# Moving a layernorm's normalisation from VectorE to GpSimd, two pairs ahead, and taking out the barriers between phases

## Chip, cores and metric

The kernel runs on one core of a Trainium2 chip. The metric is the time of one execution on the device in microseconds (us), over all of its work: the loads of x and the weights, five phases, and the store. Lower is better.

## What is computed

The input x is 32 sequences of 256 tokens of 128 numbers in fp32, 8192 tokens. Four sublayers follow one another, each on a layernorm without gain or bias, each added to x:

```python
x = x + attn_a(layernorm(x))   # groups of 16 tokens attend within themselves, one head of 128
x = x + ffn(layernorm(x))
x = x + attn_b(layernorm(x))   # 16 heads of 8 over groups, with b_qkv, W_out, b_out
x = x + ffn(layernorm(x))

def layernorm(x): return (x - mean(x)) / sqrt(var(x) + 1e-5)     # over the last axis

# attn_a
q, k, v = xh @ Wq.T + bq, xh @ Wk.T + bk, xh @ Wv.T + bv        # xh: x as (b, 16, 16, 128)
out = softmax(q @ k.T) @ v
# attn_b
qkv = x @ W_qkv.T + b_qkv                                        # 384 numbers for each token
# ... softmax(q k / sqrt(8)) v, then W_out and b_out
```

`ffn` adds a gated MLP of 512 and a product-key layer that picks 8 of 2048 experts for each of 4 heads; it is not touched by the change.

## The kernel before

All of x stays in SBUF as `x_all`, 64 tiles of 128 tokens by 128 numbers. The two attentions and the q, k, v stage work on pairs of tiles, 32 pairs; the feed-forward works on single tiles. The five phases are `attn_a`, `ffn`, `qkv`, `attn_b` and `ffn`. The second attention is made of two of them: `qkv` writes q, k and v of all tokens through `qkv_sb` to a buffer in HBM (`qkv_scratch`), and `attn_b` loads them back as `rows`.

Each engine runs its own instruction stream, in order, and waits on semaphores that others raise (`wait_ge`, then `sem_inc` by -1 takes the token). VectorE (DVE) is `..._dve`, ScalarE `..._act`, TensorE `..._pe`, GpSimd `..._pool`, and SyncE (SP) issues the DMAs. The order within each stream is written out by hand. At the end of a phase every engine calls `end_phase`: it drains, raises `phase_end` and waits until all four have.

`run_pairs` calls `step(engine, k, p)` for k = -2 to 33, p being the parity that selects a buffer. The steps at both ends are unrolled and those in the middle are a hardware loop of two steps. In step k of `attn_a` and `qkv`, VectorE takes the statistics of pair k+2 (L327, L330) and GpSimd turns the variance into 1/sqrt(var + eps) (L351, L353). VectorE normalises pair k+1 into `h2` (L342), TensorE transposes it to `ps_sim` (L362) and ScalarE copies it to `h2_t` (L370). The rest of the step of `attn_a` is then, in each engine's order:

- TensorE: q and k of pair k, v of pair k, scores of k-1, the transpose of the probabilities of k-2, the transpose of the normalised pair k+1, and probabilities times v of k-2.
- VectorE: statistics, normalisation, masking of the scores of k-1 (L381) and their maximum (L384), the reciprocal of the sums of k-2 (L389), the bias of v of pair k (L393), and the addition to x of k-2 (L399).
- ScalarE: the biases of q and k (L411), the copy of the turned probabilities (L417), the copy of the turned h (L370), and the exponentials of k-1 (L423).

In `qkv` TensorE has the product of pair k and the transpose of k+1, VectorE adds the bias from PSUM to `qkv_sb` (L491), and SP stores each pair (L520). At the end of `qkv` GpSimd clears `q_pad` (L477), and at the start of `attn_b` VectorE clears `q_pad2` (L679), while SP loads the first rows; GpSimd splits these (L593 and after).

Of the kernel before, what the change touches and what calls it, by code (L numbers as in the profile page):

```python
# [5 lines left out]
ALU = mybir.AluOpType  # L6
# [6 lines left out]
P = 128  # L13
# [11 lines left out]
def build_program(nc, a, out, scratch_tok, phases):  # L25
    NT = a["x"].shape[1] // D
    with ExitStack() as ctx:
# [97 lines left out]
        q_pad = sb_attn("q_pad", [P, 2, 4, 4, 2, P], F16)  # L125
        q_pad2 = sb_attn("q_pad2", [P, 2, 4, 4, 2, P], F16)
# [87 lines left out]
        a_rstd = sem("a_rstd")  # L214
# [87 lines left out]
        def run_pairs(eng, step):  # L302
            for k in range(-2, 2):
                step(eng, k, k % 2)
            with eng.Fori(0, (NB - 4) // 2) as i:
                step(eng, i * 2 + 2, 0)
                step(eng, i * 2 + 3, 1)
            for k in range(NB - 2, NB + 2):
                step(eng, k, k % 2)
# [9 lines left out]
        def pair_stats_dve(dve, k, p, loading=False):  # L319
            if not is_pair(k, 2):  # L320
                return
            if loading:

                dve.wait_ge(x_ready, 1)
                dve.sem_inc(x_ready, -1)
            for half in range(2):
                dve.bn_stats(stats2[:, p, half, :], x2(k + 2, half))  # L327
            dve.drain()
            for half in range(2):
                i = dve.bn_aggr(mv2[:, p, half, :], stats2[:, p, half, :])  # L330
            i.then_inc(a_mv, 1)

        def pair_norm_dve(dve, k, p):
            if not is_pair(k, 1):
                return

            dve.wait_ge(a_rstd, 1)
            dve.sem_inc(a_rstd, -1)
            if not is_pair(k, 2):
                dve.drain()  # L340
            for half in range(2):
                i = dve.tensor_scalar(h2[:, 1 - p, half, :], x2(k + 1, half), mv2[:, 1 - p, half, 0:1],  # L342
                                      rstd2[:, 1 - p, half, 0:1], ALU.subtract, ALU.mult)
            i.then_inc(a_h, 1)

        def pair_norm_pool(pool, k, p):
            if not is_pair(k, 2):
                return
            pool.wait_ge(a_mv, 1)
            pool.sem_inc(a_mv, -1)  # L350
            pool.tensor_scalar(rstd2[:, p, :, 1], mv2[:, p, :, 1], EPS, None, ALU.add)  # L351
            pool.drain()
            pool.tensor_tensor(rstd2[:, p, :, 0], rstd2[:, p, :, 1], exponents[:, 0:1].to_broadcast([P, 2]),  # L353
                               ALU.pow).then_inc(a_rstd, 1)

        def pair_turn_pe(pe, k, p):
            if not is_pair(k, 1):
                return
            pe.wait_ge(a_h, 1)
            pe.sem_inc(a_h, -1)  # L360
            for half in range(2):
                i = pe.transpose(ps_sim[:, 0, half * P:half * P + P], h2[:, 1 - p, half, :], ident[:, :])  # L362
            i.then_inc(a_ht, 1)

        def pair_turn_act(eng, k, p):
            if not is_pair(k, 1):
                return
            eng.wait_ge(a_ht, 1)
            eng.sem_inc(a_ht, -1)
            eng.activation(h2_t[:, 1 - p, :], ps_sim[:, 0, 0:2 * P], ACT.Copy).then_inc(a_ht_copied, 1)  # L370


        def attn_a_dve(dve):
            def step(dve, k, p):
                pair_stats_dve(dve, k, p, loading=True)
                pair_norm_dve(dve, k, p)
# [98 lines left out]
        def qkv_pool(pool):  # L475
            run_pairs(pool, pair_norm_pool)
            pool.memset(q_pad[:, :, :, :, :, :].rearrange("p a u j s r -> p (a u j s r)").bitcast(F32), 0.0)  # L477


        def qkv_dve(dve):  # L480
            def step(dve, k, p):
                pair_stats_dve(dve, k, p)
                pair_norm_dve(dve, k, p)
                if is_pair(k):

                    dve.wait_ge(b_slot_free, 1)
                    dve.sem_inc(b_slot_free, -1)
                    for half in range(2):
                        dve.wait_ge(b_qkv, 1)
                        dve.sem_inc(b_qkv, -1)  # L490
                        dve.tensor_tensor(qkv_sb[:, p, half, :], ps_w[:, half, 0:3 * D], qkv_bias[:, :],  # L491
                                          ALU.add).then_inc(b_qkv_copied, 1)
                    dve.drain().then_inc(b_qkv_out, 1)
# [60 lines left out]
        def attn_b_sp(sp):  # L554
# [15 lines left out]
            def step(sp, k, p):  # L570
                if is_pair(k, 1):
                    pad(sp, p + 1, q_xt, q_pad, b_qt_copied, b_padded)
                if at(k, 0):
                    sp.wait_ge(b_cleared, 1)
# [52 lines left out]
        def attn_b_dve(dve):  # L627
# [51 lines left out]
            dve.memset(q_pad2[:, :, :, :, :, :].rearrange("p a u j s r -> p (a u j s r)").bitcast(F32), 0.0)  # L679
            dve.drain().then_inc(b_cleared, 1)  # L680
# [585 lines left out]
        def _(sp):  # L1266
# [25 lines left out]
            for n, ph in enumerate(phases):  # L1292
                if ph in engine_work["sp"]:
                    engine_work["sp"][ph](sp)
                    sp.wait_ge(phase_end, N_ENG * (n + 2))
            sp.wait_ge(phase_end, N_ENG * (len(phases) + 1))
# [4 lines left out]
        def _(pool):  # L1301
# [4 lines left out]
            for n, ph in enumerate(phases):  # L1306
# [4 lines left out]
                end_phase(pool, n + 2)  # L1311

        @block.vector
        def _(dve):
# [6 lines left out]
            dve.sem_inc(b_slot_free, 2)  # L1321
            dve.sem_inc(b_rows_free, 4)
# [27 lines left out]
            for n, ph in enumerate(phases):  # L1350
# [4 lines left out]
                end_phase(dve, n + 2)  # L1355

        @block.scalar
        def _(eng):
# [13 lines left out]
            for n, ph in enumerate(phases):  # L1372
# [4 lines left out]
                end_phase(eng, n + 2)  # L1377

        @block.tensor
        def _(pe):  # L1380
# [8 lines left out]
            for n, ph in enumerate(phases):  # L1389
# [4 lines left out]
                end_phase(pe, n + 2)  # L1394
# [49 lines left out]
```

## Time and profile before

| | us |
|---|---|
| runs of the kernel before: median of 3 | 2774.47 |
| their lowest and highest | 2774.01 and 2775.34 |
| the profiled execution's own time | 2769.48 |
| its span in the profile | 2767.7 |
| busy, PE / DVE / ACT / POOL | 2523.7 / 2221.6 / 1459.6 / 1663.9 |

The profile is one execution, recorded by the hardware. PE is TensorE's products and PEld its weight loads, DVE is VectorE, ACT ScalarE, POOL GpSimd. A name such as `PEq` or `DVEq` is that engine's sequencer, where waits are held; an idle time put down to it ended when the wait at that line was met. L12 is line 12 of the kernel. Matmuls are pipelined, so a span of PE is not PE at its peak.

### The profile page before, as it was taken

Reading aid. Unit: us, or ns where it says so; the run is one execution under the profiler, and the core shown is the slowest. Engines: PE = TensorE matmul, PEld = TensorE weight load, DVE = VectorE, ACT = ScalarE, POOL = GpSimd, SP = SyncE. Lnnn points to the kernel's source line nnn. Section 1 sums busy time; section 2 is a strip of 40 time slices with the busy share of each in tenths; the row PEclk is TensorE's granted clock in tenths of the full one; section 3 lists DMA queues with packets and bytes.
Section 4 is the critical chain, followed back from the end, with each engine's and each line's share of the span. In section 5 each row is a group of like instructions: output and inputs, shape, how many; then the busy total and the mean of one; then the engine's idle time right before and its main releaser. Section 6 shows DMA issues by size and latency. Waiting matters only on the chain. (4 is left out here: it accounts for less than half of the span.)

```text
span 2767.7 us, 87652 instructions
## 1 busy us (share of the span) xinstructions
PE 2523.7 (91%) x29840; PEld 2119.1 (77%) x29840; DVE 2221.6 (80%) x6508; ACT 1459.6 (53%) x2693; POOL 1663.9 (60%) x2374
## 2 busy tenths in 40 slices
PE   5769999999999998658999999979999999999997
PEld 4659999999999998325555555469999999999996
DVE  6768888888888887667777777568888888888885
ACT  4545555555555554116777777745555555555552
POOL 2247787778777786232222222167777877787774
PEclk9989999999999999889999999989999999999999
DMA  3000000000000000243333333100000000000002
GB/s 125 0 9 17 18 19 19 19 15 19 19 19 17 17 19 21 97 109 56 54 53 53 53 54 54 28 13 20 19 15 19 19 19 18 16 19 19 19 16 77
DMA packets 205554, 89.25 MB, mean 32 GB/s; under 512 B 145456, under 2 KB 187696, under 8 KB 204592
## 3 DMA queue, kind: packets, MB, share of 16 engines
q1 hardware_dynamic: 205488, 88.40, 14.4%
q8 instruction: 38, 0.62, 0.1%
q14 instruction: 28, 0.23, 0.0%
HBM read 21.24 MB, written 16.78 MB: 14 GB/s over the span
## 5 line engine op out<-in xcount | busy, mean ns | idle before, releaser
L270 PE MATMUL ps_g<-diag,onehot 128*128 128x64 f16 x8192 | 522.6, 246 | 25.3 <-PEq L1221 12.8
L270 PEld LDWEIGHTS ps_g<-diag,onehot 128*128 128x128 f16 x8192 | 477.4, 123 | 48.0 <-issue 45.8
L270 PE MATMUL ps_w<-h_parts,w_high 128*128 128x128 f16 x5120 | 485.4, 219 | 28.0 <-PEq L1197 28.0
L1123 ACT ACTIVATE act<-ps_w 128x512 f32<-128x512 f32 x640 | 380.3, 595 | 227.3 <-ACTq L1122 227.0
L270 PEld LDWEIGHTS ps_pv<-up_rows,hid 128*128 128x128 f32 x4096 | 477.0, 192 | 23.4 <-issue 5.9
L270 PE MATMUL ps_pv<-up_rows,hid 128*128 128x128 f32 x4096 | 478.4, 275 | 4.4 <-PEq L1231 4.1
L270 PE MATMUL ps_w<-h_parts,w_low 128*128 128x128 f16 x2560 | 456.9, 219 | 0.0
L637 DVE TENSOR_REDUCE row_max<-ps_sim 128x2 f32<-128x512 f32 x512 | 345.9, 690 | 131.8 <-DVEq L636 125.9
L270 PEld LDWEIGHTS ps_w<-h_parts,w_high 128*128 128x128 f16 x5120 | 393.7, 98 | 61.2 <-issue 49.4
L953 DVE TENSOR_TENSOR hid<-ps_g,act 128x512 f32<-128x512 f32 x512 | 341.0, 685 | 93.3 <-DVEq L948 93.2
L1156 ACT ACTIVATE w_parts_t<-weight_t 128x512 f16<-128x512 f32 x128 | 80.7, 630 | 622.7 <-ACTq L1155 622.7
L915 DVE TENSOR_TENSOR onehot<-key_no,y_pair_t 128x4096 f16<-128x4096 f16 x128 | 400.8, 3131 | 10.4
L1070 POOL TENSOR_TENSOR over<-score,best 128x512 f32<-128x512 f32 x128 | 402.5, 3144 | 0.0
L695 ACT ACTIVATE prob_b<-ps_w 128x512 f32<-128x512 f32 x512 | 300.4, 600 | 155.9 <-ACTq L694 154.6
L1084 POOL TENSOR_TENSOR w_parts_t<-weight_t,w_parts_t 128x512 f16<-128x512 f32 x128 | 148.0, 1156 | 230.0 <-POOLq L1083 225.6
L270 PEld LDWEIGHTS ps_w<-h_parts,w_low 128*128 128x128 f16 x2560 | 250.8, 98 | 0.0
L885 DVE MAX8 top<-ps_sim 128x8 f32<-128x128 f32 x1024 | 212.7, 282 | 14.6 <-DVEq L883 14.6
L270 PE MATMUL ps_w<-q_pad,k_xt 128*128 128x256 f16 x1024 | 196.5, 274 | 23.3 <-PEq L758 20.5
L270 PE MATMUL ps_sim<-k_xt,q_pad 128*128 128x256 f16 x1024 | 199.1, 278 | 11.5 <-PEq L746 10.9
L593 POOL MEMSET q_x<- 128x64 f16 x32 | 4.9, 152 | 330.9 <-POOLq L591 330.9
L1153 ACT ACT_TABLE_LOAD x128 | 164.2, 1283 | 32.7 <-ACTq L1152 32.7
L270 PE MATMUL ps_pv<-up_rows,hid_mlp 128*128 128x128 f32 x1024 | 178.3, 297 | 0.0
(134 smaller groups left out, 4768.8 us busy)
## 6 DMA issues: line engine op xcount, KB each, us to landing
diag<-w_parts_t SPq DMA_DIRECT2D x512, 64.0 KB, 2.0
q_pad<-q_xt SPq DMA_DIRECT2D x256, 64.0 KB, 2.1
qkv_scratch<-qkv_sb SPq DMA_DIRECT2D x32, 384.0 KB, 2.5
rows<-qkv_scratch SPq DMA_DIRECT2D x32, 384.0 KB, 4.5
x_all<-in_x SPq DMA_DIRECT2D x4, 1024.0 KB, 10.7
out_x<-x_all SPq DMA_DIRECT2D x1, 4096.0 KB, 11.1
w_full<-in_down_t SPq DMA_DIRECT2D x1, 1024.0 KB, 6.3
up_rows<-in_up_rows SPq DMA_DIRECT2D x1, 1024.0 KB, 14.1
```

The source lines that it names most:

```text
L270: return pe.matmul(o, l, r, start=start, stop=stop)
L593: pool.memset(q_x[:, p, :, :, NX:NX + 2], 0.0)
L637: dve.tensor_reduce(row_max[:, p % 2, :, hd], ps_sim[:, hd % 2, :].rearrange("p (s r) -> p s r", s=2), AX_X, ALU.max).then_inc(b_smax_free, 1)
L695: eng.activation(prob_b[:, hd % 8, :, :].rearrange("p s r -> p (s r)"), ps_w[:, hd % 2, :], ACT.Exp, scale=SCALE).then_inc(b_prob, 1)
L885: dve.max(top[:, l, :], ps_sim[:, l // 4, (l % 4) * KEYS:(l % 4 + 1) * KEYS])
L915: dve.tensor_tensor(onehot[:, p, :, :].rearrange("p g (k two) -> p g k two", two=2), key_no[:, :].rearrange("p (k two) -> p k two", two=2) ...
L953: dve.tensor_tensor(part(hid[:, :, :]), gb, part(act[:, p, 0:16, :]), ALU.mult).then_inc(g_free, 1)
L1070: pool.tensor_tensor(over[:, :, :, :], score[:, :, :, :], pairs(best[:, :, TOP - 1], False), ALU.subtract)
L1084: pool.tensor_tensor(w_parts_t[:, 1, :, :], weight_t[:, :, :], w_parts_t[:, 0, :, :], ALU.subtract).then_inc(lows_ready, 1)
L1123: return eng.activation(act[:, p, c:c + 4, :].rearrange("p c t -> p (c t)"), ps_w[:, b % 2, :], ACT.Silu)
L1153: eng.activation(shifted_e[:, :], shifted[:, :], ACT.Exp).then_inc(exps_ready, 1)
L1156: eng.activation(w_parts_t[:, 0, :, :], weight_t[:, :, :], ACT.Copy).then_inc(part_ready, 1)
```

## The change

- The two instructions with which VectorE normalised a pair (`pair_norm_dve`) are gone. GpSimd, which had the variances, now also subtracts the mean and multiplies by 1/sqrt(var + eps), each as one instruction over both tiles of a pair (128x256, fp32), with a drain between dependent ones.
- It does so one pair further ahead, and so do the others: in step k, VectorE takes the statistics of pair k+3, and GpSimd, TensorE's transpose and ScalarE's copy handle pair k+2. `run_pairs` begins at k = -3. The transposed pair goes to the `ps_sim` bank of its parity.
- Two semaphores guard the buffers and have two tokens each at the start. VectorE waits for `a_mv_free` before the statistics, which GpSimd gives when the subtraction is over. GpSimd waits for `a_h_free` before the subtraction, which ScalarE gives when the pair has been transposed.
- `end_phase` between phases is gone, on all engines and for SP; one remains ahead of the first phase and one behind the last.
- `q_pad` and `q_pad2` become two halves of one buffer, and GpSimd clears both at the end of `qkv`. VectorE's clearing is gone. SP waits for the clearing (`b_cleared`) ahead of its first padding DMA.

The diff, without the declarations of the semaphores and the same replacement of `end_phase` on VectorE, ScalarE and TensorE:

```diff
--- before.py
+++ after.py
@@
 
         ctx_raw = sb_attn("ctx_raw", [P, 4, 2 * P])
         rows = sb_attn("rows", [P, 4, 32, 24])
-        q_pad = sb_attn("q_pad", [P, 2, 4, 4, 2, P], F16)
-        q_pad2 = sb_attn("q_pad2", [P, 2, 4, 4, 2, P], F16)
+        q_pads = sb_attn("q_pads", [P, 2, 2, 4, 4, 2, P], F16)
+        q_pad, q_pad2 = q_pads[:, 0, :, :, :, :, :], q_pads[:, 1, :, :, :, :, :]
         first_memory = ExitStack()
 
         def sb_first(name, shape):
@@
 
 
         def run_pairs(eng, step):
-            for k in range(-2, 2):
+            for k in range(-3, 2):
                 step(eng, k, k % 2)
-            with eng.Fori(0, (NB - 4) // 2) as i:
+            with eng.Fori(0, (NB - 6) // 2) as i:
                 step(eng, i * 2 + 2, 0)
                 step(eng, i * 2 + 3, 1)
-            for k in range(NB - 2, NB + 2):
+            for k in range(NB - 4, NB + 2):
                 step(eng, k, k % 2)
 
         def is_pair(k, ahead=0):
@@
 
 
         def pair_stats_dve(dve, k, p, loading=False):
-            if not is_pair(k, 2):
+            if not is_pair(k, 3):
                 return
             if loading:
 
                 dve.wait_ge(x_ready, 1)
                 dve.sem_inc(x_ready, -1)
+
+            dve.wait_ge(a_mv_free, 1)
+            dve.sem_inc(a_mv_free, -1)
             for half in range(2):
-                dve.bn_stats(stats2[:, p, half, :], x2(k + 2, half))
+                dve.bn_stats(stats2[:, 1 - p, half, :], x2(k + 3, half))
             dve.drain()
             for half in range(2):
-                i = dve.bn_aggr(mv2[:, p, half, :], stats2[:, p, half, :])
+                i = dve.bn_aggr(mv2[:, 1 - p, half, :], stats2[:, 1 - p, half, :])
             i.then_inc(a_mv, 1)
-
-        def pair_norm_dve(dve, k, p):
-            if not is_pair(k, 1):
-                return
-
-            dve.wait_ge(a_rstd, 1)
-            dve.sem_inc(a_rstd, -1)
-            if not is_pair(k, 2):
-                dve.drain()
-            for half in range(2):
-                i = dve.tensor_scalar(h2[:, 1 - p, half, :], x2(k + 1, half), mv2[:, 1 - p, half, 0:1],
-                                      rstd2[:, 1 - p, half, 0:1], ALU.subtract, ALU.mult)
-            i.then_inc(a_h, 1)
 
         def pair_norm_pool(pool, k, p):
             if not is_pair(k, 2):
@@
             pool.sem_inc(a_mv, -1)
             pool.tensor_scalar(rstd2[:, p, :, 1], mv2[:, p, :, 1], EPS, None, ALU.add)
             pool.drain()
-            pool.tensor_tensor(rstd2[:, p, :, 0], rstd2[:, p, :, 1], exponents[:, 0:1].to_broadcast([P, 2]),
-                               ALU.pow).then_inc(a_rstd, 1)
+            pool.tensor_tensor(rstd2[:, p, :, 0], rstd2[:, p, :, 1], exponents[:, 0:1].to_broadcast([P, 2]), ALU.pow)
+            pool.drain()
+
+            pool.wait_ge(a_h_free, 1)
+            pool.sem_inc(a_h_free, -1)
+            pair = x[:, bass.ds((k + 2) * (2 * D), 2 * D)].rearrange("p (a d) -> p a d", a=2)
+            pool.tensor_tensor(h2[:, p, :, :], pair, mv2[:, p, :, 0:1].to_broadcast([P, 2, D]), ALU.subtract)
+            pool.drain().then_inc(a_mv_free, 1)
+            pool.tensor_tensor(h2[:, p, :, :], h2[:, p, :, :], rstd2[:, p, :, 0:1].to_broadcast([P, 2, D]),
+                               ALU.mult).then_inc(a_h, 1)
 
         def pair_turn_pe(pe, k, p):
-            if not is_pair(k, 1):
+            if not is_pair(k, 2):
                 return
             pe.wait_ge(a_h, 1)
             pe.sem_inc(a_h, -1)
             for half in range(2):
-                i = pe.transpose(ps_sim[:, 0, half * P:half * P + P], h2[:, 1 - p, half, :], ident[:, :])
+                i = pe.transpose(ps_sim[:, p, half * P:half * P + P], h2[:, p, half, :], ident[:, :])
             i.then_inc(a_ht, 1)
 
         def pair_turn_act(eng, k, p):
-            if not is_pair(k, 1):
+            if not is_pair(k, 2):
                 return
             eng.wait_ge(a_ht, 1)
             eng.sem_inc(a_ht, -1)
-            eng.activation(h2_t[:, 1 - p, :], ps_sim[:, 0, 0:2 * P], ACT.Copy).then_inc(a_ht_copied, 1)
+            eng.sem_inc(a_h_free, 1)
+            eng.activation(h2_t[:, p, :], ps_sim[:, p, 0:2 * P], ACT.Copy).then_inc(a_ht_copied, 1)
 
 
         def attn_a_dve(dve):
             def step(dve, k, p):
                 pair_stats_dve(dve, k, p, loading=True)
-                pair_norm_dve(dve, k, p)
                 if is_pair(k, -1):
 
                     dve.wait_ge(a_scores, 1)
@@
             run_pairs(pool, pair_norm_pool)
 
         def qkv_pool(pool):
+            pads = q_pads[:, :, :, :, :, :, :].rearrange("p n a u j s r -> p (n a u j s r)").bitcast(F32)
             run_pairs(pool, pair_norm_pool)
-            pool.memset(q_pad[:, :, :, :, :, :].rearrange("p a u j s r -> p (a u j s r)").bitcast(F32), 0.0)
+            pool.memset(pads, 0.0)
+            pool.drain().then_inc(b_cleared, 1)
 
 
         def qkv_dve(dve):
             def step(dve, k, p):
                 pair_stats_dve(dve, k, p)
-                pair_norm_dve(dve, k, p)
                 if is_pair(k):
 
                     dve.wait_ge(b_slot_free, 1)
@@
                     sp.dma_start(dst[s, p % 2, :, j, :, :], src[s, p % 2, :, :, :]).then_inc(padded, 16)
 
             def step(sp, k, p):
+                if at(k, -1):
+                    sp.wait_ge(b_cleared, 1)
                 if is_pair(k, 1):
                     pad(sp, p + 1, q_xt, q_pad, b_qt_copied, b_padded)
-                if at(k, 0):
-                    sp.wait_ge(b_cleared, 1)
                 if is_pair(k):
                     pad(sp, p, q_xt2, q_pad2, b_qt2_copied, b_padded2)
                 if is_pair(k, 3):
@@
                         add_x(dve, k - 1)
                     if s == 12 and is_pair(k, 3):
                         copy_qt(dve, p + 3)
-            dve.memset(q_pad2[:, :, :, :, :, :].rearrange("p a u j s r -> p (a u j s r)").bitcast(F32), 0.0)
-            dve.drain().then_inc(b_cleared, 1)
             run_batches(dve, step)
             dve.drain()
 
@@
             for n, ph in enumerate(phases):
                 if ph in engine_work["sp"]:
                     engine_work["sp"][ph](sp)
-                    sp.wait_ge(phase_end, N_ENG * (n + 2))
-            sp.wait_ge(phase_end, N_ENG * (len(phases) + 1))
+            sp.wait_ge(phase_end, N_ENG * 2)
             sp.dma_start(out, x[:, :]).then_inc(stored, 16)
             sp.wait_ge(stored, 16)
 
@@
 
                     pool.wait_ge(loaded_rest, 16 * n_rest)
                 engine_work["pool"].get(ph, lambda e: None)(pool)
-                end_phase(pool, n + 2)
+            end_phase(pool, 2)
 
         @block.vector
         def _(dve):
@@
             dve.sem_inc(out_free, 1)
             dve.sem_inc(g_free, 2)
             dve.sem_inc(b_slot_free, 2)
+            dve.sem_inc(a_mv_free, 2)
+            dve.sem_inc(a_h_free, 2)
             dve.sem_inc(b_rows_free, 4)
             dve.sem_inc(b_smax_free, 2)
             dve.sem_inc(b_qx_free, 4)
...
```

## Rows read from the trace of the kernel before

**Rows 1.** Windows of the middle of attention, then of q, k, v: us, busy (x instructions), clock, DMA

```profile
45.50:141.71 96.21, 75.44 (x480) 62.57 (x480) 76.50 (x290) 56.86 (x192) 22.78 (x49) 1.00 0.00 0
1138.00:1205.20 67.20, 44.22 (x144) 21.59 (x145) 54.85 (x194) 9.20 (x24) 22.99 (x49) 1.00 0.39 141
```

**Rows 2.** Timeline of one attention step: start us, us, engine, line, operation, [idle before]

```profile
48.34 0.61 PE L270 MATMUL ps_g<-qk_a 128*128 128x128 f32 x4
...
49.27 0.42 DVE L381 TENSOR_TENSOR masked<-ps_g,block_mask 128x256 f32<-128x256 f32 x1
...
49.38 0.71 POOL L353 TENSOR_TENSOR rstd<-rstd,exponents 128x2 f32<-128x2 f32 x1
...
49.76 0.42 DVE L384 TENSOR_REDUCE neg_row<-masked 128x2 f32<-128x256 f32 x1
...
50.65 0.17 DVE L389 RECIPROCAL prob_inv<-prob_sum 128x2 f32<-128x2 f32 x1 [0.47 <-DVEq L388]
...
50.72 1.10 PE L270 MATMUL ps_w<-h_t,qk_t 128*128 128x256 f32 x4 [0.21 <-PEq L436]
...
51.00 0.19 ACT L423 ACTIVATION_READ_ACCUMULATOR prob<-masked,neg_row 128x1 f32 x1
...
52.10 0.61 PE L270 MATMUL ps_g<-qk_a 128*128 128x128 f32 x4
52.16 0.49 DVE L327 BATCH_NORM_STATS2 stats<-x_all 128x6 f32 x2
...
52.72 0.25 DVE L330 BATCH_NORM_AGGREGATE mv<-stats 128x2 f32<-128x6 f32 x2
53.01 0.60 DVE L342 TENSOR_SCALAR h<-x_all,mv,rstd 128x128 f32 x2
...
53.52 0.42 DVE L381 TENSOR_TENSOR masked<-ps_g,block_mask 128x256 f32<-128x256 f32 x1
```

**Rows 3.** Timeline of all engines, start and end of the first attention

```profile
24.68 0.24 POOL L351 TENSOR_SCALAR rstd<-mv 128x2 f32<-128x2 f32 x1 [20.44 <-POOLq L350]
...
32.07 1.10 PE L270 MATMUL ps_w<-h_t,qk_t 128*128 128x256 f32 x4 [0.81 <-PEq L436]
...
161.60 0.29 DVE L873 BATCH_NORM_STATS2 stats<-x_all 128x6 f32<-128x128 f32 x1 [0.24 <-DVEq L274]
```

**Rows 4.** Timeline of all engines, start and end of the q, k, v stage

```profile
1118.12 0.23 POOL L351 TENSOR_SCALAR rstd<-mv 128x2 f32<-128x2 f32 x1 [16.47 <-POOLq L350]
...
1213.27 1.53 PE L270 MATMUL ps_w<-qkv_t,h_t 128*128 128x384 f32 x4 [0.81 <-PEq L505]
1214.31 1.20 DVE L491 TENSOR_TENSOR qkv_sb<-ps_w,qkv_bias 128x384 f32<-128x384 f32 x2 [1.47 <-DVEq L490]
```

**Rows 5.** Timeline of GpSimd in the first feed-forward, two waits before instructions

```profile
618.00 0.45 POOL L1033 TENSOR_SCALAR share<-last_up,rest,sw_last 128x128 f32<-128x128 f32 x1 [0.18 <-issue]
618.71 0.79 POOL L1036 TENSOR_TENSOR x_all<-x_all,share 128x128 f32 x1 [0.26 <-issue]
```

**Rows 6.** GpSimd's power, L353: duration ns min/median/max, first and last start

```profile
L353 POOL TENSOR_TENSOR rstd<-rstd,exponents x64: 707/707/729, 25.1 to 1207.6; 128x2 f32<-128x2 f32 x64
```

**Rows 7.** Groups of GpSimd's instructions by line: busy us, mean ns | idle us before them

```profile
L1068 POOL TENSOR_TENSOR shifted<-score,best 128x512 f32<-128x512 f32 x128 | 148.1, 1157 | 0.0
...
L1076 POOL TENSOR_TENSOR score_e<-shifted_e,rz 128x512 f32<-128x512 f32 x128 | 132.6, 1036 | 5.8 <-POOLq L1028 4.1 <-POOLq L1075 1.6
...
L612 POOL TENSOR_TENSOR x_all<-x_all,out_bias 128x128 f32 (+1 forms) x64 | 27.9, 456 | 9.0 <-issue 9.0
...
L599 POOL TENSOR_TENSOR q_x<-rows,q_x 128x256 f16<-128x256 f32 x32 | 21.3, 666 | 5.1 <-issue 4.5
```

**Rows 8.** Timeline, the clearing in q, k, v and GpSimd's first work behind it

```profile
1208.26 3.51 POOL L477 MEMSET q_pad<- 128x4096 f32 x1
...
1209.11 2.80 DVE L342 TENSOR_SCALAR h<-x_all,mv,rstd 128x128 f32<-128x128 f32 x2 [0.46 <-DVEq L338]
...
1224.44 0.15 POOL L593 MEMSET q_x<- 128x64 f16 x1 [12.68 <-POOLq L591]
```

More of the change, by code:

```diff
@@ L213, in build_program @@
         a_mv = sem("a_mv")
-        a_rstd = sem("a_rstd")
+        a_mv_free = sem("a_mv_free")
+        a_h_free = sem("a_h_free")
         a_h = sem("a_h")
@@ L1354, in _ @@
                 engine_work["dve"].get(ph, lambda e: None)(dve)
-                end_phase(dve, n + 2)
+            end_phase(dve, 2)
         @block.scalar
@@ L1376, in _ @@
                 engine_work["act"].get(ph, lambda e: None)(eng)
-                end_phase(eng, n + 2)
+            end_phase(eng, 2)
         @block.tensor
@@ L1393, in _ @@
                 engine_work["pe"].get(ph, lambda e: None)(pe)
-                end_phase(pe, n + 2)
+            end_phase(pe, 2)
 PHASES = ["attn_a", "ffn", "qkv", "attn_b", "ffn"]
```

## The prediction

> **What bounds the kernel now.** I read the windows first, to learn what each stage is limited by. In the middle of the first attention no engine is full: PE is busy 75 of 96 us, VectorE 77, ScalarE 57, GpSimd 23 [rows 1]. GpSimd's 49 instructions there are two a pair, so this is 24 pairs, 96.21 / 24 = 4.01 us a pair. The q, k, v stage does 24 pairs in 67.20 us, 2.80 a pair, with VectorE at 82% and PE at 66% [rows 1]. TensorE's granted clock is 1.00 in both, the 2.4 GHz level. So both stages are loops of waits between half-busy engines, and what counts is the longest ring of waits.
>
> The timeline of one step gives the rings [rows 2]. Attention's VectorE does the masking at 49.27, the maximum at 49.76, waits 0.47 us for the PV product and takes the reciprocal at 50.65; then v, the addition to x, the statistics, the normalisation at 53.01 and the next masking at 53.52. The normalisation is in this ring and delays its successor by 53.52 - 53.01 = 0.51 us. It also holds PE, which turns h for the next pair only when VectorE has made it.
>
> **The change, part by part.**
>
> *Normalisation leaves VectorE.* 32 pairs in each stage lose two instructions, 0.51 us of ring a pair. It lets the steady attention loop go from 4.01 to 3.50 us if the idle at the reciprocal shrinks no further. Two other rings stand close behind, and I price them from the same rows:
> - PE: from scores to scores 52.10 - 48.34 = 3.76 us, of which 0.21 is the q, k product's wait for the turned h [rows 2]. With h two pairs ahead that wait goes: 3.55. The matmul ends are overlapped, so a little less is possible.
> - Scores to scores through the other engines, over two pairs: scores 48.34 to reciprocal 50.65 is 2.31; reciprocal to the next masking 53.52 - 50.65 - 0.51 = 2.36; masking to the end of the exponentials (51.00 + 0.19 - 49.27) is 1.92; PE's answer about 0.4 (an estimate from VectorE's answer to the scores, 49.27 - 48.34 - 0.61 = 0.32). Together 6.99, or 3.50 a pair.
>
> Three rings at 3.50 to 3.55: I take 3.50. The upper end is 3.8, if they interlock and give back 0.3; the lower 3.35, if PE's 3.55 is over by the overlap of its matmuls and the others by their gaps. Some 26 of the 32 steps run at the full rate: 26 x 0.51 = 13.3 us.
>
> *The ramp of attention.* The second q, k product now stands behind the turning of the third pair in PE's order. Before, it came 32.07 - 24.68 = 7.39 us after GpSimd's first instruction [rows 3]. Now it needs three whole GpSimd pairs, 3 x 2.98 - 0.1, and 0.5 for turning: 9.3 us, so 2.0 us are lost. Attention: -13.3 + 2.0 = **-11.3 us**.
>
> *GpSimd's pair.* Before: two small instructions. After, from rows: the addition of eps 0.23 [rows 4], a drain 0.18 [rows 5], the power 0.71 [rows 6], a wait and the address computation 0.26 [rows 5], the subtraction, a drain 0.18, the multiplication, and about 0.1 to the next pair (estimate; nothing drains there). The two large ones are 128x256 in fp32, a shape that isn't in the trace. The 128x128 takes 456 ns and the 128x512 subtraction 1157: between them 0.69 us for half of the larger. The 128x256 with fp16 output took 666. The only 128x512 multiplication took 1036, hence 0.63 [rows 7]. Sum: 0.23 + 0.18 + 0.71 + 0.26 + 0.69 + 0.18 + 0.63 + 0.10 = **2.98 us a pair**. Bounds: 2.85 (0.64 each, no last gap) and 3.15 (0.75 each).
>
> In attention 2.98 hides under 3.50. In the q, k, v stage it does not hide under 2.80: there GpSimd becomes the bound, and the saving on VectorE is worth nothing. Its work begins at 1118.12 [rows 4]; the 32nd product is there at 1118.12 + 32 x 2.98 - 0.1 = 1213.4. Behind it come turning (0.15 + 0.35), the product of pair 31 (about 1.4), and from the start of the last pair's product to VectorE's last addition 1214.31 + 1.20 - 1213.27 = 2.24 [rows 4]: 4.1 in all, so 1217.5 against 1215.51 now. That is **+2.0 us**. The bounds give -2.2 and +7.4.
>
> A sentence of the Trainium skill speaks against this move. GPSIMD Engine Reference, Engine selection, says that an elementwise operation with two inputs belongs on VectorE, since GpSimd is about two times slower; its section with the side-by-side accounting has 4497 ns for 2048 elements of fp32. The trace's own difference between 128 and 512 elements, 701 ns for 384, is 1.83 ns each, less than the page's mean of 2.2. By the page's rate two instructions of 256 would cost some 0.19 us a pair more, and the whole would come to 2771 (estimates from that page); the trace's row is nearer to this kernel.
>
> *The waits on a_mv_free and a_h_free.* a_mv_free is queued in front of VectorE's statistics; masking, and so the exponentials and PE, stand behind it. The subtraction of pair k+1 is over at least one GpSimd period before VectorE asks. a_h_free is given when ScalarE comes to the turned pair k and is wanted for k+2, two periods later. Both cost nothing in the steady loop; without that distance each would cost up to GpSimd's 2.98.
>
> *The two clearings.* VectorE's memset falls away and GpSimd clears both buffers, 2 x 3.51 = 7.0 us [rows 8]. It begins when pair 31's product is out, about 1213.4, and ends at 1220.4. What wants it next is GpSimd's first work on loaded rows, at 1224.44 now [rows 8] and later by the same 2 us: some 6 us of cover. Zero. Without it the end would cost the rest. SP's pads are later still. The 2.80 us of a normalisation that began within the 3.51 us memset [rows 8], some 2.2 over its usual 0.60 [rows 2], is already within the 1215.51.
>
> *Barriers.* VectorE is last at the end of each phase and first in the next; it idled 0.24 us [rows 3] between the first two. Three such borders lie on the path; 0.1 each is saved, -0.3 in all. SP loads rows behind its last store as before.
>
> **Sum:** -11.3 + 2.0 - 0.3 = -9.6 us. The profiled execution took 2769.48 us (span 2767.7) and the runs 2774.47 in the median, 5.0 more; I take the difference over to the runs: 2774.5 - 9.6 = **2765 us**.
>
> **Rivals.**
> - *Attention's other rings hold it at 3.8 us.* Then 26 x 0.21 = 5.5 less the ramp's 2.0 leaves -3.5; with +2.0 and -0.3 that is 2773. For it: three rings at one length interlock. Against: they were each read with their waits in.
> - *GpSimd's pair costs 3.2 us.* The q, k, v stage is then 2.0 + 32 x 0.22 = +9.0, the ramp 0.7 longer: 2774.5 - 10.6 + 9.0 - 0.3 = 2773. For it: the unseen 128x256 shape. Against: 666 ns for the nearest [rows 7].
> - *Slower: VectorE's instructions on SBUF shut GpSimd out.* The memset of GpSimd held VectorE's normalisation for 2.2 us [rows 8], so the two can block each other. If each SBUF-only VectorE instruction did so (statistics 0.49 and 0.25, in attention also maximum 0.42 and reciprocal 0.17, [rows 2]), the pair would cost 3.7 us in the q, k, v stage (2.0 + 32 x 0.74 = +25.7) and 4.3 in attention (26 x 0.3 + 2.0 + 2.0 = +12): about 2812. It decides once the pair takes more than 3.3 us: the stage's 2.0 + 32 x 0.32 = 12 eats attention's gain. Against: GpSimd's power took 707 ns in the median and at most 729 [rows 6], though in the step shown it ran from 49.38 to 50.09 across the maximum at 49.76, whose 0.42 was not stretched either [rows 2]. The blocking normalisation itself leaves VectorE. The Trainium skill, SBUF — State Buffer, on the two separate sides, has the pair of ports as an exclusive lock, taken by VectorE instructions in a two-port mode or with two SBUF inputs; the stalled normalisation agrees, and by that rule none of those that stay in the two stages takes it, as the others read PSUM beside SBUF.
> - *More gain:* 3.35 us in attention (26 x 0.66 - 2.0 = 15.2) and 2.85 on GpSimd (-2.2), with 0.5 for the barriers: 2757.
>
> **How the numbers follow.** Forecast as summed 0.60 (its own range 2759 to 2770); more gain 0.10; attention at 3.8, 0.12; GpSimd at 3.2, 0.11; the lock 0.07. A change of 0.2% is 5.5 us, about what a measurement of this kernel tells from none. Faster: 0.60 + 0.10 = 0.70; same: 0.12 + 0.11 = 0.23; slower 0.07. The range runs from the larger gain, 2757, to just over the two rivals without gain, 2775; below and above it lie some 2 in 10.
>
> **What would show it.** Attention's middle at 3.5 us a pair with VectorE waiting less; the q, k, v stage at about 3.0 us a pair with GpSimd busy without a pause and VectorE waiting for products; the two GpSimd instructions at 0.69 and 0.63; VectorE's statistics still 0.49 a pair; the first work on rows in attn_b at about 1224.44 - 11.3 + 2.0 - 0.3 = 1215. Wrong would be: GpSimd instructions stretched while VectorE works (the lock), VectorE waiting in front of the statistics (a_mv_free), or GpSimd's clearing ending behind the rows' arrival.

## The result, and the profile after

| | before | changed |
|---|---|---|
| runs beside each other, median us | 2774.24 (2768.76 to 2775.34, 4 runs) | 2752.94 (2751.58 to 2754.39, 4 runs) |
| ratio | | 0.9925, 95% interval [0.9913, 0.9937] |
| profiled execution, own time and span, us | 2769.48, 2767.7 | 2754.39, 2752.6 |

The changed kernel is 21.3 us faster in the medians and 15.1 us in the two profiles. The forecast was 2765; the time lies below the range of 2757 to 2775. GpSimd's busy time went up and VectorE's down, as moved; the page of the changed kernel:

```profile
PE 2527.3 (92%) x29840; PEld 2118.5 (77%) x29840; DVE 2183.4 (79%) x6379; ACT 1460.8 (53%) x2693; POOL 1742.5 (63%) x2502
```

**The two loops.** Windows over 24 pairs of the changed kernel, attention and then q, k, v (us, busy and instructions of each engine, clock, DMA share, GB/s), to lay beside [rows 1]:

```profile
44.51:129.75 85.24, 76.39 (x478) 60.40 (x478) 62.92 (x240) 57.89 (x192) 51.62 (x96) 1.00 0.00 0
1121.24:1187.96 66.72, 45.30 (x144) 20.87 (x142) 44.45 (x146) 9.19 (x24) 50.84 (x97) 1.00 0.40 145
```

GpSimd's 96 instructions are four a pair, so attention takes 85.24 / 24 = 3.55 us a pair (4.01 before, 3.50 forecast), with PE busy for 90% of it. The q, k, v loop takes 66.72 / 24 = 2.78 (2.80 before, 3.0 forecast).

What was left of PE's time in attention are these waits (us in total, times, longest), the kernel before in 45.50 to 141.71 us, then the changed one in 44.51 to 129.75:

```profile
PE ps_sim L362 <- PEq L360: 13.8, 24, 0.8
PE ps_w L270 <- PEq L436: 6.8, 24, 0.4
```

```profile
PE ps_pv L271 <- PEq L464: 8.2, 24, 0.4
```

Before, TensorE waited 0.86 us a pair for the normalised pair (to turn it, L360, and for its copy, L436). Both waits are gone. A new one of 0.34 us has come, ahead of the product with v, for ScalarE's copy of the turned probabilities (L464). TensorE's own row, with that one answer of ScalarE in it, now fills attention's period.

The timeline of GpSimd in the q, k, v loop shows what sets its 2.78:

```profile
1182.40 0.22 POOL L342 TENSOR_SCALAR rstd<-mv 128x2 f32<-128x2 f32 x1
1182.76 0.71 POOL L344 TENSOR_TENSOR rstd<-rstd,exponents 128x2 f32<-128x2 f32 x1
1183.80 0.61 POOL L350 TENSOR_TENSOR h<-x_all,mv 128x256 f32<-128x256 f32 x1 [0.33 <-POOLq L348]
1184.59 0.61 POOL L352 TENSOR_TENSOR h<-h,rstd 128x256 f32<-128x256 f32 x1 [0.18 <-issue]
1185.17 0.22 POOL L342 TENSOR_SCALAR rstd<-mv 128x2 f32<-128x2 f32 x1
```

A new pair begins 2.77 us after the last, 0.03 us before the multiplication has ended; there is no pause but the drains and the gap ahead of the subtraction. VectorE, in the same stretch, has little time over. Its own timeline and, in the two lines behind it, all that it waited for in 1121 to 1188 (us in total, times, longest):

```profile
1141.34 0.49 DVE L331 BATCH_NORM_STATS2 stats<-x_all 128x6 f32 x2 [0.70 <-DVEq L329]
...
1142.62 1.20 DVE L491 TENSOR_TENSOR qkv_sb<-ps_w,qkv_bias 128x384 f32<-128x384 f32 x2 [0.48 <-DVEq L490]
```

```profile
DVE stats L331 <- DVEq L329: 12.6, 24, 0.7
DVE qkv_sb L491 <- DVEq L490: 5.5, 11, 1.2
```

The gap in front of the statistics, 0.70 and 0.35 us in turn, stands at the wait for `a_mv_free`, but it is not a wait for GpSimd. It is the same 0.70 and 0.35 in e6, where GpSimd's pair is 3.37 us long, and in e7, where GpSimd idles in every pair. It is VectorE's own time between its drain and its next instruction, the longer one apparently in the step that ends in the branch of the hardware loop. What VectorE does wait for is the product, 5.5 / 24 = 0.23 us a pair. So its own row is some 2.55 us long, close behind GpSimd's 2.78.

The statistics are still 0.49 us a pair, and both large GpSimd instructions took 612 to 616 ns each time, beside whatever VectorE did (all 64 of each, attention and q, k, v):

```profile
L350 POOL TENSOR_TENSOR h<-x_all,mv x64: 612/612/616, 26.8 to 1194.7; 128x256 f32<-128x256 f32 x64
...
L352 POOL TENSOR_TENSOR h<-h,rstd x64: 612/612/616, 27.6 to 1195.5; 128x256 f32<-128x256 f32 x64
```

**The ramp and the clearing.** Lines of the changed kernel's timeline that answer to [rows 3], [rows 4] and [rows 8]:

```profile
25.42 0.24 POOL L342 TENSOR_SCALAR rstd<-mv 128x2 f32<-128x2 f32 x1 [21.18 <-POOLq L341]
...
34.49 0.77 PE L271 MATMUL ps_w<-h_t,qk_t 128*128 128x256 f32 x1
...
1105.81 0.29 DVE L935 TENSOR_TENSOR x_all<-ps_pv,x_all 128x128 f32<-128x128 f32 x1 [4.15 <-DVEq L934]
1106.02 0.48 DVE L331 BATCH_NORM_STATS2 stats<-x_all 128x6 f32<-128x128 f32 x2
...
1196.06 6.93 POOL L477 MEMSET q_pads<- 128x8192 f32 x1
1197.61 1.20 DVE L491 TENSOR_TENSOR qkv_sb<-ps_w,qkv_bias 128x384 f32<-128x384 f32 x2 [1.44 <-DVEq L490]
1199.69 1.02 DVE L491 TENSOR_TENSOR qkv_sb<-ps_w,qkv_bias 128x384 f32<-128x384 f32 x2 [0.88 <-DVEq L490]
1208.53 0.15 POOL L593 MEMSET q_x<- 128x64 f16 x1 [5.54 <-POOLq L591]
```

The second q, k product is 34.49 - 25.42 = 9.07 us behind GpSimd's first instruction (7.39 before, 9.3 forecast). At the border into q, k, v VectorE goes on after no wait. The clearing of both buffers ends at 1202.99, and GpSimd then idles 5.54 us for the rows: covered. It began at 1196.06; 32 pairs at 2.98 us would have had it begin 6.4 us later.

**By stage.** In every profile I cut the span at the same instructions: VectorE's first statistics of each stage, and the start of the last addition in q, k, v (L491 in the changed kernel). The last 11.9 us of each span, the store among them, are left out. All in us; the kernels from e1 on are those of the experiments.

| | span | lead-in | attention | first ffn | q, k, v | attn_b | second ffn |
|---|---|---|---|---|---|---|---|
| before | 2767.7 | 23.6 | 138.0 | 955.5 | 97.9 | 588.2 | 952.6 |
| changed | 2752.6 | 24.3 | 128.6 | 953.1 | 94.2 | 587.4 | 953.1 |
| e1, changed again | 2750.8 | 25.0 | 127.7 | 952.5 | 93.8 | 586.8 | 953.2 |
| e2, barriers only | 2772.3 | 23.8 | 139.6 | 954.8 | 99.1 | 587.3 | 955.8 |
| e3, with barriers | 2752.1 | 23.9 | 128.7 | 955.1 | 93.5 | 585.9 | 953.1 |
| e4, lead only | 2770.2 | 24.6 | 136.8 | 957.4 | 99.3 | 586.7 | 953.5 |
| e5, engine only | 2763.2 | 23.8 | 128.7 | 956.3 | 97.3 | 588.4 | 956.8 |
| e6, GpSimd + 0.6 us | 2773.7 | 22.5 | 130.1 | 954.0 | 112.2 | 586.3 | 956.7 |
| e7, ScalarE in q, k, v | 2744.2 | 24.4 | 128.2 | 954.1 | 85.7 | 587.3 | 952.6 |
| e8, GpSimd + 0.2 us | 2758.6 | 24.2 | 128.6 | 952.8 | 100.1 | 587.8 | 953.2 |
| e9, GpSimd written out | 2747.7 | 23.6 | 128.4 | 952.6 | 91.6 | 586.7 | 952.9 |

The stages that nobody touched differ by 2.5 to 4.9 us among these profiles, so a difference of that size in one stage of one profile is not read as an effect. The 9.4 us of attention are more than that. The 3.7 us of q, k, v are not, but they came again in e1 and e3 (93.8 and 93.5 us).

### The profile page after: what moved, and what is told of

Same layout as the page of the kernel before. It is cut to its first block and busy times, and to the rows that moved or that the text cites. A ratio compares the mean times of both kernels' runs of the same rounds, so it can differ in the third digit from the quotient of the medians.

```text
span 2752.6 us, 87885 instructions
## 1 busy us (share of the span) xinstructions
PE 2527.3 (92%) x29840; PEld 2118.5 (77%) x29840; DVE 2183.4 (79%) x6379; ACT 1460.8 (53%) x2693; POOL 1742.5 (63%) x2502
## 5 line engine op out<-in xcount | busy, mean ns | idle before, releaser
L913 DVE TENSOR_TENSOR onehot<-key_no,y_pair_t 128x4096 f16<-128x4096 f16 x128 | 401.1, 3134 | 10.3
L271 PE MATMUL ps_w<-q_pads,k_xt 128*128 128x256 f16 x1024 | 196.8, 274 | 24.4 <-PEq L756 21.5
L271 PE MATMUL ps_sim<-k_xt,q_pads 128*128 128x256 f16 x1024 | 199.5, 278 | 9.9 <-PEq L744 9.3
```

Source lines behind the costliest of these rows:

```text
L271: return pe.matmul(o, l, r, start=start, stop=stop)
L913: dve.tensor_tensor(onehot[:, p, :, :].rearrange("p g (k two) -> p g k two", two=2), key_no[:, :].rearrange("p (k two) -> p k two", two=2) ...
```

## The experiments

**e1: the changed kernel again**, as the base of what runs beside it. No edit.

> The changed kernel once more, unaltered. The two profiles stand 15.1 us apart (2767.7 and 2752.6), the medians of the runs 21.3. If the rest is how executions of one kernel differ among themselves, this gives a gain of 15 to 21 us and single runs some 3 to 6 us apart, with the feed-forward stages, which the change does not touch, carrying the difference. If the gain is 21 in every pairing, all of it belongs to the change, and a second profile shows where the missing 6 are.

Measured 2754.59 (2752.62 to 2755.72, 5 runs) against 2772.85 for the kernel before (2768.70 to 2776.56, 21 runs): ratio 0.9940 [0.9926, 0.9953]. The gain is 18.3 us here and was 21.3 in the first comparison, and the two intervals overlap: 3 us are scatter. The two stages repeat within 1 us.

**e2: the barriers alone.** The kernel before without them; each of VectorE and GpSimd still clears one buffer.

```
-                end_phase(pool, n + 2)
+            end_phase(pool, 2)
```

(and so on each engine; SP waits for both clearings at its first pad)

> The kernel before with the barriers between the phases taken out and nothing else: VectorE still normalises, one pair ahead; VectorE and GpSimd clear one buffer each. Theory A (the gain is the normalisation's, the barriers lay behind VectorE's own last and first instruction): 0.3 to 1.5 us faster, within 0.1%. Theory B (the barriers held more, as the 2.4 us that the first feed-forward became shorter suggest): 4 us or more faster.

Measured 2771.97 (11 runs), ratio 0.9993 [0.9984, 1.0002]: 0.9 us in the medians. The interval reaches from 4.4 us gained to 0.6 lost, so this run alone does not rule out the 4 us of theory B.

**e3: the rest without that.** The changed kernel with the barriers put back.

> The changed kernel with the barriers between phases put back. Theory A: it keeps all but 0.3 to 1.5 us of the gain; attention 3.55 us a pair and the q, k, v stage 2.78 as in the changed kernel. Theory B: it loses 4 us or more of the gain.

Measured 2755.24, ratio 0.9942 [0.9928, 0.9955], 0.65 us above e1, and the runs of the two overlap (2753.89 to 2757.12 and 2752.62 to 2755.72). This speaks against 4 us; both ways round the medians put the barriers at about 1 us or less.

**e4: the lead alone.** VectorE still normalises, now two pairs ahead, with `a_h_free` and no barriers. The wait for `a_mv_free` is left out.

```
+            dve.wait_ge(a_h_free, 1)
+            dve.sem_inc(a_h_free, -1)
...
+                i = dve.tensor_scalar(h2[:, p, half, :], x2(k + 2, half), mv2[:, p, half, 0:1],
+                                      rstd2[:, p, half, 0:1], ALU.subtract, ALU.mult)
```

> The changed kernel with the normalisation back on VectorE as two instructions a pair, still two pairs ahead, without barriers. If the gain is VectorE's 0.51 us a pair, attention stays near 4.0 us a pair and the q, k, v stage near 2.8: some 12 us slower than the changed kernel. The rival says that what counts is that TensorE no longer waits for the turned pair: then attention falls to about 3.6 here as well, and the q, k, v stage to 2.4 or so, since VectorE's work there is 2.3 us a pair and GpSimd's pair no longer bounds it: this one is then as fast as the changed kernel or faster.

Measured 2772.95 (11 runs), ratio 1.0001 [0.9992, 1.0010]. VectorE's timeline in attention, one step of 86.65 - 82.44 = 4.21 us (the next is 3.87; 4.04 in the mean):

```profile
82.44 0.42 DVE L385 TENSOR_TENSOR masked<-ps_g,block_mask 128x256 f32<-128x256 f32 x1
82.93 0.42 DVE L388 TENSOR_REDUCE neg_row<-masked 128x2 f32<-128x256 f32 x1
83.68 0.17 DVE L393 RECIPROCAL prob_inv<-prob_sum 128x2 f32<-128x2 f32 x1 [0.33 <-DVEq L392]
...
86.14 0.60 DVE L345 TENSOR_SCALAR h<-x_all,mv,rstd 128x128 f32 x2
86.65 0.42 DVE L385 TENSOR_TENSOR masked<-ps_g,block_mask 128x256 f32<-128x256 f32 x1
```

The normalisation sits at the same place ahead of the masking, and TensorE still waits for it, 23.1 us over 24 pairs (45.5 to 141 us; all that it waited for):

```profile
PE ps_sim L365 <- PEq L363: 23.1, 24, 1.2
```

The lead by itself buys nothing, in q, k, v neither (99.3 us). What counts is that the instructions leave VectorE.

**e5: the engine alone.** GpSimd normalises, one pair ahead as before.

```
-            pair = x[:, bass.ds((k + 2) * (2 * D), 2 * D)].rearrange("p (a d) -> p a d", a=2)
+            pair = x[:, bass.ds((k + 1) * (2 * D), 2 * D)].rearrange("p (a d) -> p a d", a=2)
```

> The changed kernel with GpSimd's normalisation one pair ahead instead of two (statistics of k+2, turning of k+1), without barriers. Theory A (VectorE's instructions are the gain, the second pair of lead is not needed): GpSimd's pair of 2.8 us fits into the one step of 3.55 that is left in attention, and the q, k, v stage stays bound by GpSimd at 2.78: within 2 us of the changed kernel. Rival (the lead carries GpSimd's latency): TensorE waits for the turned pair again, attention goes to 4 us a pair and more, 10 us slower than the changed kernel or worse.

Measured 2758.99 (2756.92 to 2764.94, 5 runs) against 2775.51 (17 runs), ratio 0.9941 [0.9928, 0.9954]. Attention is 128.7, so the second pair of lead is worth nothing there. The q, k, v stage is 3.1 us longer than in the changed kernel, and GpSimd's timeline shows where: at the stage's start it pauses four times, 4.1 us together, for VectorE's statistics, and what it loses it never makes up, since it is the bound. Two of the four:

```profile
1118.91 0.22 POOL L342 TENSOR_SCALAR rstd<-mv 128x2 f32<-128x2 f32 x1 [0.73 <-POOLq L341]
...
1123.38 0.22 POOL L342 TENSOR_SCALAR rstd<-mv 128x2 f32<-128x2 f32 x1 [1.65 <-POOLq L341]
```

The changed kernel has one such pause, of 0.34 us. The pauses fall where TensorE is slow: in e5 its granted clock is 0.85 from 1120 to 1140 us, for 1.00 in the changed kernel, and the product at 1122.46 still takes 2.90 us, where the changed kernel's take 1.53 from 1121.79 on. VectorE's statistics stand behind its addition, which waits for these products. Whether the shorter lead also keeps the clock down longer is not tested. The ratios of the whole, 0.9941 here and 0.9940 in e1, show no loss, so the 3 us rest on one profile.

**e6: GpSimd's pair 0.6 us longer.** In both stages the subtraction is done once more, into a spare tile.

```
+            pool.tensor_tensor(spare[:, p, :, :], pair, mv2[:, p, :, 0:1].to_broadcast([P, 2, D]), ALU.subtract)
```

> The changed kernel with one more subtraction of 128x256 a pair on GpSimd, into a tile that nobody reads, in front of the real one: 0.57 us more a pair in both stages. If GpSimd bounds the q, k, v stage and only that one, that stage goes from 2.78 to 3.35 us a pair, 18 us in all, and attention (3.55 against 3.35) stays. If the two engines shut each other out, or GpSimd's latency matters in attention too, attention goes up with it and the total by 25 us or more.

Measured 2776.75 (12 runs), ratio to before 1.0008 [0.9999, 1.0016]. Attention is 130.1 instead of 128.6; three pairs of the ramp at 0.58 us more would be 1.7. The q, k, v stage is 112.2 instead of 94.2, which is 32 x 0.56, and a pair in its loop takes 3.37 us for 2.78. GpSimd's time is free in one stage and paid in full in the other.

**e7: no large work on GpSimd in q, k, v.** There, GpSimd makes rstd and -mean x rstd with four small instructions, and ScalarE, 14% busy in this stage, applies them. Attention stays.

```
+            for half in range(2):
+                i = eng.activation(h2[:, p, half, :], x2(k + 2, half), ACT.Identity, scale=rstd2[:, p, half, 0:1],
+                                   bias=shift2[:, p, half, 0:1])
+            i.then_inc(a_h, 1)
```

> The changed kernel, but in the q, k, v stage ScalarE normalises (two instructions a pair with scale 1/sqrt(var + eps) and bias -mean/sqrt(var + eps)); GpSimd makes only those numbers, with four small instructions. If GpSimd's 2.78 us is the bound there, what remains is GpSimd at about 2.0, VectorE at about 2.2 and TensorE at 2.0 a pair: 2.3 us a pair, some 15 us less for the stage and 2739 us in all. If something else stands at 2.7 (the stores, VectorE's ring), less than 4 us are gained.

Measured 2745.43 (2745.32 to 2746.02, 4 runs), ratio 0.9894 [0.9879, 0.9908]: faster than both kernels. The stage is 85.7, 8.5 us less than in the changed kernel, where 15 had been expected: the loop stops at 2.50 us a pair, not 2.3. Its timeline says why:

```profile
1139.71 0.49 DVE L333 BATCH_NORM_STATS2 stats<-x_all 128x6 f32 x2 [0.70 <-POOLq L370]
...
1140.28 0.25 DVE L336 BATCH_NORM_AGGREGATE mv<-stats 128x2 f32<-128x6 f32 x2
...
1140.63 1.20 DVE L519 TENSOR_TENSOR qkv_sb<-ps_w,qkv_bias 128x384 f32<-128x384 f32 x2
...
1142.18 0.49 DVE L333 BATCH_NORM_STATS2 stats<-x_all 128x6 f32 x2 [0.35 <-DVEq L331]
```

From statistics to statistics 1142.18 - 1139.71 = 2.47 us, of which 1.94 are work, 0.35 the gap in front of the statistics that the changed kernel has too, and the rest short gaps. The next gap is 0.70 again; the profile puts some of these down to GpSimd (L370), which in truth idles 0.55 us or more in every pair of this loop. VectorE's own row of instructions is nearly the whole period, and the expectation had left its gaps out.

**e8: GpSimd's pair as long as forecast.** One more small instruction a pair, in q, k, v alone, so that its pair takes 2.98 us.

```
+            if extra:
+                pool.tensor_scalar(spare[:, p, :, 0], mv2[:, p, :, 1], EPS, None, ALU.add)
```

> The changed kernel, and in the q, k, v stage alone GpSimd makes one more small instruction a pair, an addition of eps to two numbers in a partition into a spare tile (nothing reads it). It took 0.22 us each time it ran in the changed kernel, so GpSimd's pair becomes about 2.98 us, the figure of the prediction. Theory A (the failed step is the size of GpSimd's pair and the rest of the working for this stage holds): the loop goes from 2.78 to 2.97 or 2.98 us a pair, the stage from 94.2 to about 100.5 us, so 2 to 3 us over the 97.9 of the kernel before, as was predicted for such a pair; attention stays at 128.6; the whole is 6.4 us longer than the changed kernel, about 2760. Theory B (a pair has 0.2 us of slack somewhere, and the stage was not set by GpSimd alone): the loop stays at 2.78 to 2.85 and the whole within 2 us of the changed kernel.

Measured 2759.58 (2758.52 to 2760.70, 5 runs) against 2772.29 (9 runs), ratio 0.9954 [0.9941, 0.9968]; attention 128.6, q, k, v 100.1 us. GpSimd's timeline:

```profile
1151.20 0.21 POOL L343 TENSOR_SCALAR rstd<-mv 128x2 f32<-128x2 f32 x1
1151.56 0.71 POOL L345 TENSOR_TENSOR rstd<-rstd,exponents 128x2 f32<-128x2 f32 x1
1152.24 0.22 POOL L347 TENSOR_SCALAR spare<-mv 128x2 f32<-128x2 f32 x1
1152.80 0.61 POOL L353 TENSOR_TENSOR h<-x_all,mv 128x256 f32<-128x256 f32 x1 [0.34 <-POOLq L351]
1153.59 0.61 POOL L355 TENSOR_TENSOR h<-h,rstd 128x256 f32<-128x256 f32 x1 [0.18 <-issue]
1154.17 0.22 POOL L343 TENSOR_SCALAR rstd<-mv 128x2 f32<-128x2 f32 x1
```

With the pair at 2.97 to 2.98 us the stage is 2.2 us longer than before (forecast +2.0), with theory A.

**e9: a shorter gap.** GpSimd's 32 pairs in q, k, v written out, so that no address comes from a register.

```
-            run_pairs(pool, pair_norm_pool)
+            for k in range(-2, NB - 2):
+                pair_norm_pool(pool, k, k % 2)
```

> The changed kernel, and in the q, k, v stage alone GpSimd's 32 pairs are written out, with addresses known ahead, in place of the loop with an address computed from a register. In the changed kernel the gap ahead of the subtraction is 0.34 us in the loop and 0.24 in the steps written out, and a pair is 2.78 and 2.68. Theory A (the gap is the address computation, and GpSimd's pair is the stage's period): 26 pairs gain 0.10 us each, the stage is 2.6 us shorter, about 91.6, and the whole 2750 to 2752. Theory B (the loop's gap was hidden by VectorE's own ring near 2.7 us a pair): the loop comes to 2.75 and the stage to 93 or more. Theory C (the longer program costs GpSimd instruction loading): gaps of several us between pairs, and the stage is longer than 94.2.

Measured 2749.44 (2748.72 to 2751.99, 5 runs), ratio 0.9919 [0.9906, 0.9933]; the stage is 91.6 us, as theory A has it. The gap ahead of the subtraction is now 0.24 us in 31 of 32 pairs (0.53 in one), the pair 2.68:

```profile
1149.22 0.22 POOL L342 TENSOR_SCALAR rstd<-mv 128x2 f32<-128x2 f32 x1
1149.58 0.71 POOL L344 TENSOR_TENSOR rstd<-rstd,exponents 128x2 f32<-128x2 f32 x1
1150.53 0.61 POOL L350 TENSOR_TENSOR h<-x_all,mv 128x256 f32<-128x256 f32 x1 [0.24 <-POOLq L348]
1151.32 0.61 POOL L352 TENSOR_TENSOR h<-h,rstd 128x256 f32<-128x256 f32 x1 [0.18 <-POOLq L341]
1151.90 0.22 POOL L342 TENSOR_SCALAR rstd<-mv 128x2 f32<-128x2 f32 x1
```

The whole came out 0.6 us below theory A's 2750 to 2752. It is 5 us under e1 in the medians, of which the stage explains 2 to 3. So e9 is faster than the changed kernel, and slower than e7, whose q, k, v stage no longer has these instructions.

## Why the prediction was wrong, step by step

| step | forecast, us | changed - before, profiles | e1 - before, profiles |
|---|---|---|---|
| attention, with its ramp | -11.3 | -9.4 | -10.3 |
| q, k, v | +2.0 | -3.7 | -4.1 |
| barriers | -0.3 | in the stages (about -1 or less by e2, e3) | |
| all else (lead-in, ffn, attn_b) | 0 | -2.0 | -2.5 |
| sum | -9.6 | -15.1 | -16.9 |

**The step that failed is "GpSimd's pair", 2.98 us.** It measured 2.78, below the lower bound of 2.85. Part by part: addition of eps and drain 0.41 forecast, 0.36 measured; power 0.71, 0.71; wait and address 0.26, 0.34; subtraction 0.69, 0.61; drain 0.18, 0.18; multiplication 0.63, 0.61; gap to the next pair +0.10, -0.03. The largest error is the last gap, 0.13 us, where an instruction that waits for nothing starts before the one ahead of it has ended. The next is the subtraction, 0.08 us, where I drew a line between 456 ns for 128 elements and 1157 for 512 [rows 7]; the step from 128 to 256 turned out to cost only 612 - 456 = 156 ns. The gap ahead of the subtraction was 0.08 us too short. Times 32 pairs, 0.20 us is 6.4 us; the stage came out 5.7 below the forecast. That the mechanism was right and only this size was off is shown by e8: with the pair brought up to 2.98 the stage was 100.1, against 97.9 + 2.0. e6 and e9 lie on both sides, 112.2 us at 3.37 and 91.6 at 2.68.

**Attention.** Forecast 3.50 us a pair, measured 3.55; the normalisation's 0.51 came back as 0.46. The cause was read rightly (e4 and e5 part engine and lead). The ramp cost 1.7 us for 2.0. The rival of 3.8 us is refuted. But that TensorE's ring came to the 3.55 of the forecast is luck. From its 3.76 us the forecast took only the 0.21 ahead of the q, k product, and the same step of the kernel before has a second wait for the normalised pair, ahead of its turning:

```profile
49.50 0.41 PE L362 MATMUL ps_sim<-ident,h 128*128 128x128 f32 x2 [0.34 <-PEq L360]
```

Without both, 0.86 us a pair, this ring would have been 4.01 - 0.86 = 3.15 us. What holds it near 3.5 is the 0.34 us for ScalarE's copy, which the forecast did not have. Before, TensorE came to that product only behind the turning at 49.50, and the copy was there. The 3.55 is also a mean: VectorE's maskings stand 3.9 and 3.2 us apart in turn (4.26 and 3.75 before), and the forecast took single steps of either kind for its rings.

**The rule against the move.** The Trainium skill (GPSIMD Engine Reference, Engine selection) would leave the two-input work on VectorE for being about two times faster there. The sizes agree: 2 x 0.61 us on GpSimd for 0.60 on VectorE [rows 2], though VectorE did both operations in one instruction, so that this is not the page's comparison of one operation. The conclusion doesn't hold here: in attention VectorE's time was in the ring and GpSimd's was free (e6), and in q, k, v the one took the other's place as the bound.

**The lock.** Refuted: no large GpSimd instruction took more than 616 ns, no power more than 729, and VectorE's statistics kept their 0.49 us. Its addition from PSUM took its usual 1.20 us at 1197.61, within GpSimd's memset, where the normalisation before had been held to 2.80 [rows 8]. The Trainium skill (SBUF — State Buffer, on the two separate sides) has an exclusive lock only for some VectorE instructions, and the trace agrees with that for those left.

**a_mv_free, a_h_free, the clearing, the barriers.** All four were costed at 0 to -0.3 us and nothing contradicts it. The sign named for a_mv_free, VectorE waiting in front of the statistics, seems to be there in q, k, v (0.35 and 0.70 us, in turn), but e6 and e7 have the same gaps, so they are not that wait.

**What is left.** A right price for the pair would have given -9.6 - 5.7 = -15.3, 2759 us. That is within the range, so this step alone does not explain the 2752.9 measured. Against the profiles the corrected sum is right (-15.1 and -16.9), in part because attention gained 1 to 2 us less than forecast and the stages put at 0 some 2 us more. The other 6 us lie between profiles and runs: the forecast took its difference of profiles over to the medians, but the profile of the kernel before is 4.8 us under its median and that of the changed kernel 1.5 above. Some 3 of the 6 went in the second comparison (18.3 us between the medians in place of 21.3). The rest is not located. 2 to 3 us of it may be in the first feed-forward, which took 954.8 to 957.4 us in the three profiles in which VectorE normalises and 952.5 to 956.3 in the eight others. A steady tile there lasts 14.47 us in all. Between the kernel before and the changed one the difference is in the first tiles: the first two additions to x (L937 before) stand 15.66 us apart for 14.60. TensorE's granted clock is low there for a while (0.86 in the mean over the first 60 us, in both kernels). But tiles that much longer also turn up where all kernels have the same code: in the second feed-forward of e5 the third interval of VectorE's statistics is 17.30 us for 14.83. Whether the change moves that clock, or one execution differs from another, no run here tells.

## What to carry to other kernels

Price the engine that takes work over by its full period, instruction starts and gaps included, before deciding which engine will bound the loop: 0.2 us a pair was the difference between a stage that loses 2 us and one that gains 4. Moving work to an engine that takes twice as long for it paid here, where the slow engine had slack and the fast one was in the ring. When you take a wait out of a ring, look for all waits of the same kind in it, and for the wait that shows next. After each move look for the next idle engine: ScalarE, 14% busy in q, k, v, took the same work and gave another 8.5 us.

## What the runs showed of the chip that I had not expected

- A GpSimd subtraction or multiplication of 128x256 in fp32, one operand a value repeated along the row, takes 612 ns, a third more than the 456 of a 128x128 one and about half of the 1157 of a 128x512 one.
- GpSimd instructions with nothing between them start some 0.03 us before the last has ended; a drain between them makes it 0.15 to 0.18 us of idle, a drain with a wait and a semaphore step 0.24, and with an address from a register 0.34. Writing out 32 pairs took 2.6 us off a stage whose bound is GpSimd.
- A GpSimd memset of 128x8192 in fp32 takes 6.93 us, and VectorE's addition from PSUM runs through it at its usual 1.20 us.
- VectorE had 0.35 us between the drain behind its addition and the next statistics, with a semaphore and an address from a register between, and 0.70 in every second step, whether the pair took 2.50, 2.78 or 3.37 us. Such gaps are part of an engine's period and look like waits in the profile.
